# Two result rows per token, read back and summed at the end; norm chains cut into steps, gate folded in

### What is the reference?

```python
# x (16,3,96,96), txt (16,128,256); D = 256, T = 165 tokens a sequence, 16 sequences = 2640 tokens
h = concat(tokens(x), txt)                 # 37 patch tokens and 128 text tokens
h = h + attention0(layernorm(h))           # 16 heads, causal, rotary
h = h + W2(gelu(W1(layernorm(h))))         # low-rank feed-forward, 64 -> 1024 -> 64
h = h + attention1(layernorm(h))           # a second layernorm inside, 16 heads, no mask
n = layernorm(h)
logits = n @ gate_w                        # 8 experts
w, e = top_2(softmax over the two best)
h = h + sum over the 2 experts: w_k * (silu(n @ w1[e_k]) @ w2[e_k])
```

### What was edited?

- `h_rows` becomes `y_rows` with two rows a token and one for each empty lane. The expert results are written there without adding, and a write waits for no other; a result buffer waits for the write of two blocks before. After the last block the rows are read back in 8 chunks on two queues, the two results are summed with each other and with `h`, and each chunk is sent to `out`.
- The gate's logits are computed in the second attention: 8 columns beside the radius column give the gate of the input (scaled by `inv`), 8 columns beside the output projection give the gate of what the attention adds; `gate_tensor` and `gate_vector` prepare the weights, centred over the features. Norm, transposes and gate products leave the routing block; the row scale is applied to the difference of the two best logits. ScalarE writes the normalised rows.
- `row_norms` in the main block is replaced by `norm_steps`, the same chain in 15 or 31 steps, set between the other operations of VectorE; in the feed-forward each tile is normalised one tile ahead.

```diff
+        def norm_steps(lo, hi, o, level=None):
+
+            x, m, q, r, v, z = bst[:, o, :], mean[:, o], var[:, o], rs[:, o], vtmp[:, o], vtmp2[:, o]
+            for n in range(lo, hi):
+                if n:
+                    norm_link.hold()
+                y, t, w = (r, z, v) if n < 15 else (v, ratio[:, o], z)
+                if n == 0:
+                    norm_link.count(nc.vector.tensor_tensor(m, x[:, :, 1], x[:, :, 4], ALU.add))
+                    norm_link.count(nc.vector.tensor_tensor(v, x[:, :, 1], x[:, :, 4], ALU.subtract))
+                    norm_link.count(nc.vector.tensor_tensor(q, x[:, :, 2], x[:, :, 5], ALU.add))
...
+                elif n == 30:
+                    nc.vector.tensor_tensor(inv[:, o], inv[:, o], ratio[:, o], ALU.mult).then_inc(inv_set, 1)
+                    nc.vector.scalar_tensor_tensor(out=nmr[:, o], in0=m, scalar=-1.0, in1=r, op0=ALU.mult, op1=ALU.mult).then_inc(level, 1)
...
+        def gate_vector(dve, i):
+            dve.wait_ge(gate_mm, i + 1)
+            if i == 0:
+                dve.wait_ge(loads["late"], LATE_ALL)
+                for k in range(KD):
+                    nc.vector.scalar_tensor_tensor(out=w_rh[:, k, 1:1 + NE], in0=ps_m[:, 0:NE], scalar=-1.0 / D, in1=gate[:, k, :],
+                                                   op0=ALU.mult, op1=ALU.add).then_inc(gate_ready, 1)
+            elif i == 1:
+                nc.vector.tensor_copy(w_out[1][:, :, D:D + NE], ps_m[:, 0:KD * NE].rearrange("p (k e) -> p k e", k=KD)).then_inc(gate_ready, 1)
+            else:
+                nc.vector.tensor_copy(gate_b[:, :], ps_m[:, 0:NE]).then_inc(gate_ready, 1)
 
...
-                    nc.vector.tensor_tensor(h[:, t, :], h[:, t, :], ps_m[:, 0:D], ALU.add).then_inc(resid_done, 1)
+                    nc.vector.tensor_tensor(hx[:, t, 0:DX], hx[:, t, 0:DX], ps_m[:, 0:DX], ALU.add).then_inc(resid_done, 1)
...
                     nc.vector.tensor_tensor(per[:, t:t + 1], ps_m[:, 0:1], ratio[:, t:t + 1], ALU.mult).then_inc(per_taken, 1)
+                    dve.wait_ge(inv_set, [t < n for n in LEVELS[1]].index(True) + 1)
+                    nc.vector.scalar_tensor_tensor(out=hg[:, t, :], in0=ps_m[:, 1:1 + NE], scalar=inv[:, t:t + 1], in1=gate_b[:, :],
+                                                   op0=ALU.mult, op1=ALU.add).then_inc(per_taken, 1)
...
-                            mm = nc.tensor.matmul(ps_m[:, 0:1], xT[:, k, f], w_rh[:, k, :], start=(k == 0), stop=(k == KD - 1))
+                            mm = nc.tensor.matmul(ps_m[:, 0:1 + NE], xT[:, k, f], w_rh[:, k, :], start=(k == 0), stop=(k == KD - 1))
...
+            def quiet(s, i, p):
+
+                k = 2 * i + p
+                if s == 0:
+                    if k == 0:
+                        dve.wait_ge(stat_done, NT)
+                    norm_steps(2 * k, min(2 * k + 2, FIRST), slice(18, NT))
+                elif s == 2 and k < 6:
+                    if k == 0:
+                        dve.wait_ge(stat_done_f, 3)
+                    norm_steps(6 * k, min(6 * k + 6, SECOND), slice(0, 3), normed[1])
+                elif s in (3, 5):
+                    o = slice(3, 7) if s == 3 else slice(7, 14)
+                    if k == 0:
+                        dve.wait_ge(stat_done_f, o.stop)
+                    norm_steps(4 * k, min(4 * k + 4, SECOND), o, normed[1])
+
+            xhat(0)
             for s in ffn_steps:
-                if s == 0:
-                    dve.wait_ge(stat_done, NT)
-                    row_norms(steps, cols=slice(18, NT))
                 if 0 <= s - 1 < FG:
                     dve.wait_ge(u_done, NF * s)
                     wait(dve, f_done, len([t for t in range(NT) if (128 * t + 127) // FN <= s - 2]))
...
                         wait(dve, h_done, NF * s)
                         nc.vector.tensor_copy(pT[(s + 1) % 2][:, :], ps_qk[:, 0:FN]).then_inc(p_ready, 1)
                     for t in ts[i:i + 1]:
-                        xhat(t)
+                        if t + 1 < NT:
+                            xhat(t + 1)
                         x_in(t)
+                    quiet(s, i, 0)
                     for t in done[i:i + 1]:
                         residual(t)
+                    quiet(s, i, 1)
                     if s in BESIDE:
                         beside(BESIDE[s], i)
...
-                        sp.dma_start(h_rows[0:128 * full_tiles, :].rearrange("(t p) d -> p t d", p=128), h[:, 0:full_tiles, :]).then_inc(h_written, 16)
-                        sp.dma_start(h_rows[128 * full_tiles:NTOK, :], h[0:NTOK - 128 * full_tiles, full_tiles, :]).then_inc(h_written, 16)
...
-                        sp.wait_ge(zeros_set, 1)
-                        sp.dma_start(h_rows[NTOK:NTOK + BK, :], zeros[:, :]).then_inc(h_written, 16)
-                        sp.wait_ge(xhat_ready, NT)
-                        full = NTOK // 128
-                        sp.dma_start(x_rows[0:128 * full, :].rearrange("(t p) d -> p t d", p=128), xr[:, 0:full, :]).then_inc(rows_written, 16)
-                        sp.dma_start(x_rows[128 * full:NTOK, :], xr[0:NTOK - 128 * full, full, :]).then_inc(rows_written, 16)
-                        sp.wait_ge(rows_written, 32)
-                        sp.wait_ge(h_written, 48)
 
...
-                        row_norms(link)
-                        for t in range(NT):
-                            nc.vector.tensor_scalar(xr[:, t, :], h[:, t, :], mean[:, t:t + 1], rs[:, t:t + 1],
-                                                    ALU.subtract, ALU.mult).then_inc(xhat_ready, 1)
-                        dve.wait_ge(lg_done, NT)
-                        link(nc.vector.tensor_copy(lg[:, :, :], ps_y[:, 0:NT * NE].rearrange("p (t x) -> p t x", x=NE)))
...
+                        row_norms(link)
+                        link(nc.vector.tensor_tensor(ex[:, :], best[1][:, :], best[0][:, :], ALU.subtract))
+                        nc.vector.tensor_tensor(ex[:, :], ex[:, :], rs[:, :], ALU.mult).then_inc(diff_done, 1)
...
-                            nc.vector.tensor_tensor(marks[i][:, :, 0, :], in_block[:, :, :], on_blocks(token_1), ALU.mult)
+                            nc.vector.tensor_tensor(marks[i][:, :, 0, :], in_block[:, :, :], on_blocks(choice_1[:, i, :]), ALU.mult)
...
-                        link(nc.vector.scalar_tensor_tensor(out=empty[:, :], in0=empty[:, :], scalar=spare_1[:, 0:1], in1=lanes[:, 0, :],
-                                                            op0=ALU.mult, op1=ALU.add))
+                        link(nc.vector.tensor_tensor(empty[:, :], empty[:, :], spare_1[:, :], ALU.mult))
+                        link(nc.vector.tensor_tensor(empty[:, :], empty[:, :], lanes[:, 0, :], ALU.add))
                         link(nc.vector.tensor_scalar(lane_add[:, :], empty[:, :], -1.0, None, ALU.add))
                         link(nc.vector.tensor_scalar(lane_row[:, :], lanes[:, 0, :], 1.0, -1.0, ALU.max, ALU.add))
+                        link(nc.vector.tensor_scalar(lane_row[:, :], lane_row[:, :], 1, None, ALU.logical_shift_right))
...
+                        for lo, hi in ((0, 7), (7, 14), (14, full_tiles)):
+                            for t in range(lo, hi):
+                                nc.scalar.activation(xr[:, t, :], h[:, t, :], ACT.Identity, bias=nmr[:, t:t + 1], scale=rs[:, t:t + 1]).then_inc(xhat_ready, 1)
+                            act.wait_ge(xhat_ready, hi)
+                            act.dma_start(x_rows[128 * lo:128 * hi, :].rearrange("(t p) d -> p t d", p=128), xr[:, lo:hi, :]).then_inc(rows_written, 16)
+                        t, n = full_tiles, NTOK - 128 * full_tiles
+                        nc.scalar.activation(xr[:, t, :], h[:, t, :], ACT.Identity, bias=nmr[:, t:t + 1], scale=rs[:, t:t + 1]).then_inc(xhat_ready, 1)
+                        act.wait_ge(xhat_ready, NT)
+                        act.dma_start(x_rows[128 * t:NTOK, :], xr[0:n, t, :]).then_inc(rows_written, 16)
+                        act.wait_ge(rows_written, 64)
...
-                        def transposes(t, p):
-                            pe.wait_ge(xhat_ready, t + 1)
-                            wait(pe, xT_ready, t - 1)
-                            for k in range(KD):
-                                mm = nc.tensor.transpose(turned[p][:, 128 * k:128 * k + 128],
-                                                         xr[:, t, 128 * k:128 * k + 128], ident[:, :])
-                            mm.then_inc(xhatT_done, 1)
-
-                        def logits(t, p):
-                            pe.wait_ge(xT_ready, t + 1)
-                            for k in range(KD):
-                                mm = nc.tensor.matmul(ps_y[:, NE * t:NE * t + NE], xTr[p][:, k, :], gate[:, k, :],
-                                                      start=(k == 0), stop=(k == KD - 1))
-                            mm.then_inc(lg_done, 1)
-
-
-                        transposes(0, 0)
-                        for t in range(1, NT):
```

(158 more changed lines are left out.)

59 lines of the change are left out of this document (26 added, 33 removed).

### What did one profiled run look like?

How to read it: one execution, slowest core, us unless ns; L and a number is a source line. 1 busy time by engine, 2 the same in 40 slices (tenths; PEclk the granted TensorE clock), 3 DMA queues, 4 the chain that set the end, 5 groups by cost and what they waited for, 6 DMA issues and landing times. The chain is left out here.

```text
span 1163.1 us, 26777 instructions
## 1 busy us (share of the span) xinstructions
PE 964.5 (83%) x10797; PEld 633.9 (54%) x10798; DVE 651.2 (56%) x1589; ACT 385.5 (33%) x664; POOL 250.3 (22%) x228
## 2 busy tenths in 40 slices
PE   6388999999858688778989888999974799999992
PEld 4145666666622233445666565666664566666661
DVE  3547777677744547678687686876445322222220
ACT  1135555554303124334444343443211122222220
POOL 1110401010000002221212121210000255555552
PEclk9769999999959889889999898999955899999997
DMA  7210000000000000000000000000066033333334
GB/s 270 90 32 2 4 3 3 2 3 3 2 1 1 0 1 1 1 1 2 2 2 2 2 2 2 2 2 2 2 251 229 23 58 60 54 59 59 54 59 111
DMA packets 25730, 42.34 MB, mean 36 GB/s; under 512 B 6003, under 2 KB 19656, under 8 KB 25448
## 3 DMA queue, kind: packets, MB, share of 16 engines
q0 software_dynamic: 9408, 12.85, 6.9%
q1 hardware_dynamic: 13900, 25.45, 6.2%
q10 hardware_dynamic: 2316, 2.50, 0.6%
HBM read 28.22 MB, written 14.66 MB: 37 GB/s over the span
## 5 line engine op out<-in xcount | busy, mean ns | idle before, releaser
L602 DVE TENSOR_REDUCE nm<-s_ps 128x4 bf16<-128x220 f32 (+1 forms) x160 | 132.1, 842 | 87.2 <-PE s_ps L966 87.1
L823 ACT ACTIVATE prob<-st_ps 128x660 f32<-128x660 f32 (+1 forms) x128 | 110.1, 860 | 189.3 <-PE st_ps L997 189.3
L527 POOL TENSOR_TENSOR ru<-ru,rw 128x512 f32<-128x512 f32 x42 | 53.7, 1279 | 410.4 <-DVE rw L573 410.4
L1014 PE MATMUL ps_y<-prob,vblk 128*32 128x165 f32 (+2 forms) x1536 | 100.3, 290 | 3.4 <-DVE xT L610 2.6
L1014 PE MATMUL ps_y<-prob,ones_v 128*32 128x165 f32 (+2 forms) x1536 | 97.4, 284 | 0.0
L1486 POOL DMA_INDIRECT h_rows<-y_out,lane_add x49 | 77.4, 1580 | 89.4 <-DMA h_rows<-y_out,lane_add 79.1
L905 PE MATMUL ps_qk<-w_qk,xT 128*128 128x512 f32 x168 | 86.8, 641 | 2.2 <-DVE rw L573 1.8
L606 DVE RECIPROCAL rec<-ps_y 128x165 f32<-128x165 f32 x64 | 75.9, 1187 | 15.6 <-PE ps_y L1014 15.6
L1481 POOL DMA_INDIRECT x_in<-x_rows,lane_row x49 | 48.6, 991 | 137.5 <-POOLq L1285 118.6
L1014 PEld LDWEIGHTS ps_y<-prob,ones_v 128*32 128x32 f32 x1536 | 66.4, 111 | 10.9
L1014 PEld LDWEIGHTS ps_y<-prob,vblk 128*32 128x32 f32 x1536 | 56.5, 110 | 27.9 <-issue 8.1
(11 more groups left out here) (232 smaller groups left out, 1788.2 us busy)
## 6 DMA issues: line engine op xcount, KB each, us to landing
w<-in_w SPq DMA_DIRECT2D x16, 512.0 KB, 11.5
h<-in_txt SPq DMA_DIRECT2D x1, 2688.0 KB, 15.1
out<-h_rows SPq DMA_DIRECT2D x1, 2640.0 KB, 10.4
h_rows<-h SPq DMA_DIRECT2D x1, 2560.0 KB, 9.9
x_rows<-xhat_r SPq DMA_DIRECT2D x1, 2560.0 KB, 19.6
wide<-in_patches SPq DMA_DIRECT2D x3, 592.0 KB, 6.0
x_in<-x_rows,lane_row POOLq DMA_INDIRECT x49
h_rows<-y_out,lane_add POOLq DMA_INDIRECT x49, 3.8
```

The costliest lines, as they stand in the source:

```text
L527: nc.gpsimd.tensor_tensor(ru[t % NRU][:], ru[t % NRU][:], rw[t % 2][:], ALU.add).then_inc(roped, 1)
L602: nc.vector.tensor_reduce(y, x, AX.X, ALU.max, negate=True).then_inc(max_done, 1)
L823: nc.scalar.activation(prob[g % 2][:, :, 0:WE], st_ps[:, :, 0:WE], ACT.Exp, scale=HD ** -0.5).then_inc(exp_done, 1)
L1014: mm = nc.tensor.matmul(ps_y[r:r + 32, T * i + q0:T * i + q1], vblk[b % 2][:, c, u, :] if i == 0 else ones_v[:, :], prob[g % 2][:, j, o:o ...
```

### How fast was the old version?

| what | value |
|---|---|
| time, median of 3 (lowest, highest) | 1162.24 us (1160.45, 1163.12) |
| profiled execution: time, span | 1164.94 us, 1163.1 us |
| TensorE busy, granted clock over the span | 964.5 us (83%), 0.913 |
| VectorE / ScalarE / GpSimd busy | 651.2 / 385.5 / 250.3 us |
| TensorE busy in 320 to 350, 378 to 407, 492 to 502 us | 16.18 of 30, 17.52 of 29, 2.74 of 10 us |
| granted clock in 780 to 828, 850 to 900, 900 to 1150 us | 1.00, 0.50, 0.97 |
| moved by the DMA engines, highest slice of 840 to 1163 us | 412 GB/s |
| `out<-h_rows`, issue to landing | 10.4 us |

### What was expected?

It took TensorE's waits, routing, ordered expert writes and the final transfers as what the change moves: 1162 - 22 + 2 - 26 - 15 + 16 = 1117 us, 8 times in 10 between 1100 and 1136.

### Did it help?

Faster: a run takes 5.7% less time than it did.

The changed kernel takes 1097.14 us (median of 4, 1092.05 to 1097.96) against 1162.0 us; the ratio is 0.9434, 95% interval 0.9403 to 0.9464.

The account below looks back on a forecast made before the run.

Parts of the forecast that it names:

- should stop TensorE for about half as long: Feed-forward and seam to the second attention: stepped norm chains and tiles one ahead halve TensorE's waits, 22 us less.
- The gate: Extra gate columns and a small VectorE operation for each of 21 tiles give back 2 us.
- Routing: Block start at 851.92 to logits at 882.10 goes, norm chain of about 4.3 us returns later; 26 us gained.
- 18.96 us: Part of the removed routing stretch, called idle time for TensorE.
- The expert weights: At the 412 GB/s peak they just arrive in time; in the slower case they hold back 6 us of routing's gain.
- 15 us gained, not more: Experts: without ordered accumulating writes, about 4.5 us a block, TensorE sets the pace; 15 us gained.
- A lower granted clock for TensorE: Slower case: the experts run no faster because a denser TensorE is granted a lower clock; part of ending at about 1165 us.
- The tail: After the last block, 5.4 MB read and 2.7 MB written take 27 us, 16 us more than now.

### Why was the prediction wrong?

The direction and all four contributions were named; the total was not. The forecast was 1117 us with a range from 1100 to 1136; the kernel takes 1097.14 us instead of 1162.0. The largest single gain is in the part up to routing, 33.0 us, and that is where most of the miss lies. Its main cause is that TensorE no longer waits for VectorE's normalised tiles: 31.5 us of such waits in the feed-forward became 1.6, and with both measures against them undone 35.4 us of time came back.

**The step that failed: norm chains in steps and tiles one ahead "should stop TensorE for about half as long", 22 us, less 2 us for the gate.** The profile before showed TensorE waiting 31.5 us for normalised tiles in the feed-forward and 11.9 us at the seam to the second attention. After, those two are 1.6 and 2.6 us, and the time up to routing is 33.0 us shorter, not 20. Halving was a guess: VectorE was busy only 86.75 of the 160.8 us of the feed-forward, so there was room to make the tiles earlier and not only to shorten the stops. Some new waits took their place, 5.1 us of them for the copy of the transposes, so that TensorE's idle time up to routing fell by 26.3 us (139.3 to 113.0). The other 6.7 us are a term the forecast put at nothing: TensorE's busy time fell from 712.6 to 705.9 us, at a granted clock of 0.95 instead of 0.93. With chains in one piece and no tile ahead the kernel took 1132.42 us; TensorE waited 30.0 us for tiles again, and was idle 139.3 us and busy 717.2 us up to routing. A kernel on the same chip with both measures took 1097.05 us, idle 113.3 and busy 706.1. The clock was not changed by itself in any run, so how the 6.7 us hang on the stops is not shown beyond this.

**The prediction did not part the two measures, and they are not alike.** With the chains put back in one piece but tiles still one ahead, the kernel took 1102.33 us, 5.3 us more than those 1097.05, and the feed-forward ended as early as with steps (461.2 against 461.1 us). With steps but no tile ahead it took 1112.14 us, 15.1 us more. Both undone cost 35.4 us. So the tile ahead is worth most: it holds TensorE's next input ready while a chain of 7 to 8.5 us runs. Steps matter once, where the last chain meets the second attention (one wait of 6.1 us), and as a stand-in where no tile is ahead.

**The gate: 2 us were counted, none can be seen.** With the last chain in one piece the second attention took 361.4 us with the gate columns and 362.8 us without them before, and TensorE was busy 316.55 and 316.46 us of it. The columns ride on products and operations that were there. No run left out the gate alone.

**Routing: 26 us forecast, 26.5 us measured.** The stretch from the start of the block to the logits went, and the norm chain came back later with about 4.3 us, as forecast. One row was misread on the way: 18.96 us were called idle time of TensorE, but they are VectorE's, which waited for TensorE's gate products; the sum does not rest on it. The expert weights held nothing back: from the last routing operation to the first expert result it is 14.0 us in both kernels. This is a reading of the two timelines, and no run was made on it.

**The experts: "15 us gained, not more", 21.6 us measured.** The pace was read rightly: 4.48 us a block fell to 4.14 us, TensorE's own, which gives 16 us over 48 blocks. A lower granted clock for TensorE, which the forecast feared here, did not come: it is 0.98 in both kernels. The missed term is the end of the queue. In order, the adding writes lagged behind the results, so that after the last result two more had to land one after the other, 8.9 us; now it is 3.2 us. The idle time of TensorE could not show this, since TensorE had finished. The cause is the latency of an adding write in a chain: 3.8 us to land and 0.7 us to the next, more than TensorE's 4.14 us a block. A plain write lands in 2.4 us: with plain writes kept in order the kernel took 1097.05 us, and its experts 216.3 us against 216.1 us without order. On another chip adding without order took 1104.96 us and adding in order 1128.4 us. Either half of the change, no order or no addition, would have freed the pace.

The Trainium skill, "DMA: Bandwidth & Descriptors", section "Anatomy of one DMA", gives 2.0 us plus bytes / 436 GB/s for a DMA issued by GpSimd; for 131 KB that is an estimate of 2.3 us. The plain write's 2.4 us agrees, the adding write's 3.8 us is far from it, and the measurement decides. The Trainium skill, the same title, section "Rules for kernel authors", says that an accumulating DMA reads its destination and writes it later, and that another one on the same bytes has to wait for its semaphore. That is why dropping the order had to come with rows of their own; no run here put two additions on one row without a wait.

**The tail: 16 us of loss forecast, 13.3 us measured.** The final transfers take 24.1 instead of 10.8 us. The forecast took 27 us from between two figures, 32 us at the rate of the old DRAM-to-DRAM copy (about 250 GB/s) and 20 us at the 412 GB/s peak. The transfers ran near the upper rate, mostly 371 to 407 GB/s. VectorE's sums, 0.96 us each for a full chunk, hid behind the reads. No run was made on the tail.

The sum of the misses: 13.0 us up to routing, 6.6 us in the experts, 2.7 us in the tail and half a us in routing are 22.8 us, the distance between the 45 us forecast and the 67.8 us by which the spans differ.

### What carries over to other kernels?

When TensorE waits for a small product of another engine and that engine has idle time, price the removal of the whole wait and then take off the waits that may step into its place; here two waits fell from 43.4 to 4.2 us and 5.1 us of another came. Make the product one turn ahead before cutting up the work in front of it. For a chain of writes compare landing plus reissue with the pace of the stage, and count the writes still queued behind the last result. Two cures for one stall do not add up: here 5 and 15 us alone were 35 us together, of which some 26 us were idle time of TensorE and the rest slower products.

### What did the runs show of the hardware?

An adding indirect write of 128 rows of 1 KB took 3.8 us to land and 1.58 us of GpSimd; the same write without addition 2.4 us and 0.99 us. Eight chunked reads on two queues, six of them of 0.79 MB, mixed with the output they feed, kept the DMA engines mostly at 371 to 407 GB/s. In a dependent chain on VectorE an operation on 128 x 3 and one on 128 x 21 numbers take nearly the same, mostly 0.16 and 0.18 us, one every 0.20 to 0.22 us; so two chains over half the columns each would take about twice as long as one, an estimate from these figures. The same 504 products of the feed-forward kept TensorE busy 107.8 us at a mean granted clock of 0.91, 114.2 us at 0.86 and 120.9 us at 0.82; the last is the kernel in which TensorE stopped longest, the first two have the same code in this part.
